# Local-attention layers: merged VectorE and GpSimd products, an earlier clamp, and a new order of steps

## The diff under test

VectorE's clamp of the sums of squares is put ahead of the cosine products, and the two cosine products (q and k) become one. A drain follows them now, where one before the clamp served both. GpSimd's four sine products per tile become two. The eviction of the product with v has one reciprocal and one product over both halves of the PSUM buffer, where it had two of each. `ORDER`, the order of the loop and of the segments around it, and `LAST_ORDER`, that of the last segment, have the same steps in another arrangement. The arithmetic is the same.

```diff
--- before.py
+++ after.py
@@ -57,10 +57,10 @@
 
 FIRST_ORDER = ("0000000000000000000000000050000500000050000000000005005000000000000000000000000000000000000000000011"
          "11111111111111")
-ORDER = ("0002000220000000200020020000220320203200302000000000200000033300020003000000002000300030003000000300"
-         "0300400330003000300404000440440011400401200121200000002002000120001102032002010020003200103000200301"
-         "200030300200000030000002003100030103300034303000300300041400004001000410040040404404")
-LAST_ORDER = ("2222222322233222333232333334333344444444222222232222332233233233333433334444444444")
+ORDER = ("0002000220000020002200232000002020300000000030002000200300023200003030200300000030003300403000030000"
+         "3000030030000400000040004004044401400201002120000002002020021012101120002030032031202030000031030200"
+         "300023000000000003000130003010040030000000300030001030130000400040400010401404404404")
+LAST_ORDER = ("2222222322223232333232333334333344444444222222222232323233332233333433334444444444")
 
 
 LOCAL_FRONT = [("qk", 0), ("qk", 1), ("ro", 0), ("rT", 0), ("v", 0), ("qk", 2), ("ro", 1), ("rT", 1), ("qk", 3), ("ro", 2), ("rT", 2),
@@ -547,12 +547,9 @@
                     G.tensor_tensor(lrn[:, t, :], lss[:, t, :], neg_half[:, 0:16], ALU.pow).then_inc(lrn_ready, 1)
 
                     for half in range(2):
-                        for side in range(2):
-                            G.tensor_tensor(
-                                lsq[:, t % 2, side, :, 32 * half:32 * half + 32],
-                                lqk[:, t % 2, side, :, 32 - 32 * half:64 - 32 * half],
-                                rot_s[:, l, t, side, 32 * half:32 * half + 32].unsqueeze(1).broadcast_to([P, LH, 32]),
-                                ALU.mult)
+                        to, of = slice(32 * half, 32 * half + 32), slice(32 - 32 * half, 64 - 32 * half)
+                        G.tensor_tensor(lsq[:, t % 2, :, :, to], lqk[:, t % 2, :, :, of],
+                                        rot_s[:, l, t, :, to].unsqueeze(2).broadcast_to([P, 2, LH, 32]), ALU.mult)
                     pool.drain().then_inc(lsin_ready, 1)
 
             def local(seg, turn, n):
@@ -982,11 +979,10 @@
 
                         dve.wait_ge(lraw_ready, n * 8 + l * 4 + t + 1)
                         V.tensor_reduce(lss[:, t, :], lsq[:, t % 2].rearrange("p s h d -> p (s h) d"), op=ALU.add, axis=AX)
-                        for side in range(2):
-                            V.tensor_tensor(lrs[:, t % 2, side], lqk[:, t % 2, side],
-                                            rot_c[:, l, t, side, :].unsqueeze(1).broadcast_to([P, LH, LD]), ALU.mult)
                         dve.drain()
                         V.tensor_scalar(lss[:, t, :], lss[:, t, :], 1e-24, None, ALU.max).then_inc(lss_ready, 1)
+                        V.tensor_tensor(lrs[:, t % 2], lqk[:, t % 2], rot_c[:, l, t].unsqueeze(2).broadcast_to([P, 2, LH, LD]), ALU.mult)
+                        dve.drain()
                     elif kind == "ro":
                         yield (*L, "ro", t)
                         flat = lambda v: v[:, t % 2].rearrange("p s h d -> p (s h d)")
@@ -1009,14 +1005,12 @@
                         V.tensor_reduce(lneg[:, t, :], o[:].rearrange("p (h k) -> p h k", k=P), op=ALU.max, axis=AX,
                                         negate=True).then_inc(lneg_ready, 1)
                     else:
-                        for m in range(2):
-                            o4 = o[:, 512 * m:512 * m + 4 * (LD + 1)].rearrange("p (h d) -> p h d", d=LD + 1)
-                            V.reciprocal(lrsum[:, 4 * m:4 * m + 4], o4[:, :, LD])
+                        o4 = o[:].rearrange("p (m c) -> p m c", m=2)[:, :, 0:4 * (LD + 1)].rearrange("p m (h d) -> p m h d", d=LD + 1)
+                        inverse = lrsum[:].rearrange("p (m h) -> p m h", m=2)
+                        V.reciprocal(inverse, o4[:, :, :, LD])
                         dve.drain()
-                        for m in range(2):
-                            o4 = o[:, 512 * m:512 * m + 4 * (LD + 1)].rearrange("p (h d) -> p h d", d=LD + 1)
-                            last = V.tensor_tensor(lo[:, 4 * m:4 * m + 4], o4[:, :, 0:LD],
-                                                   lrsum[:, 4 * m:4 * m + 4].unsqueeze(2).broadcast_to([P, 4, LD]), ALU.mult)
+                        last = V.tensor_tensor(lo[:].rearrange("p (m h) d -> p m h d", m=2), o4[:, :, :, 0:LD],
+                                               inverse.unsqueeze(3).broadcast_to([P, 2, 4, LD]), ALU.mult)
                         release(last, *L, "pv", t)
 
             def foot_layer(seg, turn, n, l):
```

## What the kernel has to compute

```python
q = l2norm(q) * qs                      # 8 heads of 64
k = l2norm(k) * ksc
q = q * cos * scale + rotate_half(q) * sin * scale
k = k * cos / scale + rotate_half(k) * sin / scale
...
attn = softmax(where(mask, -max, bq @ bk.T))   # windows of 64, own and previous
out = attn @ bv
x = x + out @ wo                        # then norm, gated gelu feed-forward, residual
```

## Baseline

| what | value |
|---|---|
| time, median of 3 runs | 2535.13 us (2530.96 to 2535.36) |
| profiled execution, own time / span | 2525.76 us / 2524.0 us |
| busy: TensorE, VectorE, ScalarE, GpSimd | 1853.8, 1595.8, 1388.5, 681.1 us |
| 930 to 1230 us of the span, busy of the same | 234.51, 209.08, 178.99, 86.28 us |
| granted clock of TensorE in that stretch | 0.91 |
| last 154 us of the span, busy of TensorE | 87.40 us |

### Profiler output for the unedited kernel

The page is one execution under the profiler, slowest core; times in us unless marked ns, Lnnn a source line. Parts: engine busy times, 40 slices in busy tenths (PEclk is TensorE's granted clock), DMA queues, the critical chain, the costliest instruction groups (busy, mean ns, idle before and its releaser), DMA issues.

```text
span 2524.0 us, 49969 instructions
## 1 busy us (share of the span) xinstructions
PE 1853.8 (73%) x19185; PEld 1133.2 (45%) x19185; DVE 1595.8 (63%) x2771; ACT 1388.5 (55%) x1959; POOL 681.1 (27%) x836
## 2 busy tenths in 40 slices
PE   4637577878787787878687787878687775676555
PEld 2324334545455454535455354535455344443434
DVE  5446657586766857586766857586766853564333
ACT  3516466657575655657475655667475653464333
POOL 1100014142332414142322414142322414232331
PEclk8869798989899998989898998989898997788878
DMA  4000000000000000000000000000000000000000
GB/s 118 1 5 1 1 5 1 2 1 2 10 2 1 1 11 2 2 1 2 10 2 1 1 11 2 2 1 2 11 2 1 1 5 1 1 1 5 1 1 5
DMA packets 20875, 14.77 MB, mean 6 GB/s; under 512 B 6819, under 2 KB 19469, under 8 KB 20621
## 3 DMA queue, kind: packets, MB, share of 16 engines
q1 hardware_dynamic: 20621, 11.32, 1.6%
HBM read 9.21 MB, written 2.10 MB: 4 GB/s over the span
## 4 chain that ended last, share of the span: by engine, by line
PE 49%; DVE 22%; issue 9%; ACT 9%; DVEq 7%; ACTq 2%; POOL 1%; POOLq 1%; DMA 0%; SPq 0%
PE ring L1085 11%; PE ring L1162 7%; DVE neg_max L904 6%; PE ring L1370 4%; ACT fbig L591 4%; PE ring L1293 3%; PE ring L1147 3%; DVEq L996 3%; PE ring L1334 3%; PE ring L1296 3%; PE ring L1350 3%; PE ring L1136 3%; DVE lneg L1009 2%; DVE bbig L998 2%; PE ring L1251 2%
## 5 line engine op out<-in xcount | busy, mean ns | idle before, releaser
L591 ACT ACTIVATE fbig<-ring 128x1024 f32<-128x1024 f32 (+2 forms) x640 | 684.4, 1114 | 170.7 <-PE ring L1085 81.7
L904 DVE TENSOR_REDUCE neg_max<-ring 128x2 f32<-128x1024 f32 x512 | 606.4, 1218 | 200.0 <-PE ring L1126 119.2
L547 POOL TENSOR_TENSOR lrn<-lss,neg_half 128x16 f32<-128x16 f32 x64 | 196.2, 3066 | 454.7 <-DVE lss L989 450.0
L591 ACT ACTIVATE bbig<-ring 128x1024 f32<-128x1024 f32 x192 | 190.0, 1025 | 185.4 <-PE ring L1085 121.0
L1136 PE MATMUL ring<-fbig 59*128 59x512 bf16 (+1 forms) x1024 | 210.5, 428 | 89.9 <-ACT fbig L591 54.6
L1085 PE MATMUL ring<-ident,bbig 128*128 128x128 f32 x585 | 121.5, 372 | 201.3 <-DVE bbig L998 173.3
L1162 PE MATMUL ring<-fbig,v_all 128*32 128x256 f32 x4096 | 253.6, 389 | 9.4 <-ACT fbig L591 7.4
L1147 PE MATMUL ring<-fbig 59*128 59x512 bf16 (+1 forms) x1024 | 195.3, 399 | 63.1 <-DVE neg_max L904 28.7
L591 ACT ACTIVATE lprob<-ring,lneg 128x128 f32<-128x128 f32 x512 | 139.0, 383 | 162.9 <-DVE lneg L1009 162.8
L551 POOL TENSOR_TENSOR bbig<-bbig,rot_s 128x256 f32<-128x256 f32 x256 | 199.9, 811 | 0.0
L493 POOL TENSOR_TENSOR rstd<-mv,neg_half 128x4 f32<-128x4 f32 x48 | 54.8, 1142 | 532.4 <-DVE mv L802 532.4
(11 more groups left out here) (163 smaller groups left out, 3462.2 us busy)
## 6 DMA issues: line engine op xcount, KB each, us to landing
x_next<-in_x SPq DMA_DIRECT2D x8, 256.0 KB, 3.7
out<-yb SPq DMA_DIRECT2D x8, 256.0 KB, 2.8
wl_qkv<-in_wl_qkv SPq DMA_DIRECT2D x1, 1536.0 KB
w<-in_w SPq DMA_DIRECT2D x1, 682.0 KB
rot_c<-in_rot_c SPq DMA_DIRECT2D x2, 256.0 KB
rot_s<-in_rot_s SPq DMA_DIRECT2D x2, 256.0 KB
wl_o<-in_wl_o SPq DMA_DIRECT2D x2, 256.0 KB
fbig<-in_alibi_b SPq DMA_DIRECT2D x1, 256.0 KB, 5.6
```

Source lines behind the costliest of these rows:

```text
L547: G.tensor_tensor(lrn[:, t, :], lss[:, t, :], neg_half[:, 0:16], ALU.pow).then_inc(lrn_ready, 1)
L591: return nc.scalar.activation(dst, src, func, **k)
L904: release(V.tensor_reduce(neg_max[:, g, t, 2 * pr:2 * pr + 2], take(a, "s1", *i)[:].rearrange("p (m s) -> p m s", m=2), op=ALU.max, axis=A ...
```

## On the chip

New time over old: 1.0337, so slower.

The changed kernel took 2617.58 us (median; 2611.3 to 2626.03) against 2533.05 us for the kernel before, measured beside it: a ratio of 1.0337 (95% interval 1.03 to 1.0374), about 85 us slower. The profiled execution spans 2620.1 us; before it was 2524.0.

What follows compares the result with a forecast made beforehand. The prediction saw a woven, in-order schedule of four engines as the bound, not one full engine. Gains of 8 us (VectorE) and 2 (sines), with 0 for the new order, made 10 us and 2524 us, between 2498 and 2548.

Steps and rivals of the forecast that it cites:

- the new order of the six streams: Whole steps of every stream moved against each other on all engines: credited 0 on the mean, about 18 us either way.
- The strongest way to the other side: TensorE's 173.3 us wait for VectorE's last rotation product grows by a seventh (25 us), ending at 2550 us; slower: 0.25.
- 0.10, 0.155 and 0.145 us less per tile: VectorE's merged cosine products, eviction products and reciprocals: together 0.40 us less per tile, 26 us over 64 tiles.
- The step that counted 8 us of VectorE's 21: VectorE's 26 us less 5 for added drains leaves 21; holding 29% of the chain, it counts 8 on the path.
- The up to 3 us credited to GpSimd: Two sine products instead of four and power about 1.4 us earlier: 3 us at most, 2 counted on the path.

## Afterwards

### Why the prediction was wrong

The forecast was 2524 us within 2498 to 2548, faster by 10 us; the measured time was 2617.6 us against 2533.1, slower by 85.

- **Main cause: the new order of steps.** The prediction gave the new order of the six streams "0 on the mean and about 18 us either way". With the operations of before and only the order strings replaced, the kernel took 2646.8 us against 2530.9 (ratio 1.0461); with the new operations and the old strings it took 2531.4 (ratio 1.0005). This is the step that failed: a term called unreadable was given a narrow price, and it measured 116 us. A round of the loop, in which one sequence is finished, hands the four PSUM buffers over 257 times between engines that each keep to the order, and a new string can move any of these handoffs: rounds of 283.3 us became 300.4 us by it alone, 6%.

- **How the order loses time.** In the kernel after, most rounds took 297.0 us against 283.3 before, and about half of the 13.7 us is idle time: TensorE idles 64.6 us of such a round against 58.5. The waits over the whole span show what was traded. Before, TensorE's transposes waited 173.3 us for VectorE's last rotation product. After, that wait is the first line below (us, times, longest); in the others TensorE waits for ScalarE's exponentials of the local softmax, which free a PSUM buffer:

```profile
PE ring L1079 <- DVE bbig L994: 122.9, 39, 10.9
PE ring L1130 <- ACT lprob L588: 54.7, 19, 5.8
...
PE ring L1141 <- ACT lprob L588: 33.0, 13, 4.6
...
PE ring L1079 <- ACT lprob L588: 21.3, 13, 2.2
```

  The waits for the exponentials were these before:

```profile
PE ring L1136 <- ACT lprob L591: 23.3, 6, 3.9
...
PE ring L1085 <- ACT lprob L591: 17.0, 19, 1.1
...
PE ring L1147 <- ACT lprob L591: 9.3, 13, 0.8
```

  So 50 us fewer at the rotation were paid with 59 us more here (109.0 against 49.6), and more elsewhere. The same holds for TensorE's steps in one round, each taken over the shortest duration that it has anywhere in the eight profiles: this excess fell from 15.2 to 4.0 us at the rotation's transposes and rose from 71.4 to 85.0 in all.

- **The other half is TensorE's clock.** In a long round of 297.0 us and the next of 290.1 us of the same kernel, the same products were busy 232.4 and 225.1 us. The granted clock was at 1.2 instead of 2.4 GHz for 68.3 us of the long round and for 51.2 us of the short one; a round before has 51.2 us too. In the dense stretch 85 to 113 us into the round its mean was 0.90 and 1.00, behind a stretch in which TensorE had stood repeatedly. With only the first 55 of the 284 steps of the order back in their old sequence, every round of the profiled execution took 290.0 to 290.2 us, in a settled one the mean clock of that stretch was 1.00, and the kernel took 2599.2 us. The Trainium skill, in "TensorE: Matmul & The Clock Gate", "HAM oscillation — how this bites in real kernels", says that gaps in front of TensorE let it fall back to the slow clock, so that the work behind them starts cold. The trace agrees in so far as the lower level follows stands of TensorE, with 7.3 us of busy time between the two rounds. But the steps with excesses of 6.2, 6.3, 2.3 and 5.1 us ahead of the dense stretch are in both rounds, so what let the clock fall in one of them is not shown.

- **The strongest way to the other side was named wrongly.** The prediction saw a slowdown come, if at all, from TensorE's wait of 173.3 us for VectorE's last rotation product growing by a seventh, to 2550 us in all. That wait shrank by 29%, to 122.9 us, and the order did it: 120.7 us with the new strings alone, 176.4 with the new operations alone. That the order could cost more than the operations save was right; the wait and the size were not. The loss came at other buffers and through the clock.

- **The durations per instruction were about right, but were not savings.** Predicted were 0.10, 0.155 and 0.145 us less per tile for the merged cosine product, the merged product of the eviction and the merged reciprocal; the durations fell by 0.148, 0.146 and 0.127. But successive instructions of VectorE overlap in their durations. By busy time the three merges are worth 4.2, 4.0 and 2.8 us over all 64 tiles, 11.0 in all and not 26. With the new operations in the old order VectorE's busy time fell by 0.7 us per round, where 3.3 was predicted, as its last rotation product also grew there from 1265 to 1367 ns. The round stayed at 283.3 us. The step that counted 8 us of VectorE's 21, by its share of the chain, failed too; a share of the chain is no exchange rate for a cut on that engine.

- **The earlier clamp gave back most of what it won.** It started GpSimd's power 1.2 us sooner behind the sum of squares (1.4 were predicted), and the power then ran beside VectorE's cosine product and took 3.74 us, where most had taken 2.90. The up to 3 us credited to GpSimd were not to be seen with the new operations in the old order.

What stays open: which handoffs make the 6.8 us by which even the short rounds are longer than 283.3, and what decides between the short and the long ones. Moving the scores of one local tile, to take away the largest new stall, moved the stall to the next step (an excess of 6.3 and then 6.4 us) and left the kernel at 2610.1 us, so no single adjacency is shown to carry the loss.

### What to carry to other kernels

When a change brings a new schedule along with cheaper instructions, the schedule is the change: measure it apart (old operations in the new order, new operations in the old), and in a forecast give it a range of several per cent where in-order engines share few buffers. A schedule that removes the longest wait in the table is not yet better: sum the time over the shortest of all steps, and look at the granted clock in the dense stretch behind each cluster of stalls. What a cut of instructions returns depends on the order too: the same merged instructions were worth about 29 us in the new order (2646.8 to 2617.6) and nothing measurable in the old (2530.9 and 2531.4), where the engine's share of the chain had promised 8.

### What the runs showed of the hardware

- **One kernel, two round times.** Identical rounds of one execution took 297.0 and 290.1 us, with 7.3 us between TensorE's busy times and a granted clock of 0.89 and 0.91. What decided it is not shown. With one step of the order moved both kinds came in one execution again, in another mixture, and that kernel's four runs spread from 2598 to 2619 us.

- **VectorE and GpSimd slow each other.** The power on GpSimd reads and writes only 16 elements per partition, and yet its duration depends on what VectorE does. All its instances, before and then after (ns, minimum, median, maximum):

```profile
L547 POOL TENSOR_TENSOR lrn<-lss,neg_half x64: 2898/2902/3859, 386.8 to 2457.8; 128x16 f32<-128x16 f32 x64
```

```profile
L547 POOL TENSOR_TENSOR lrn<-lss,neg_half x64: 3739/3743/3828, 398.9 to 2550.0; 128x16 f32<-128x16 f32 x64
```

  The kernel before already has both durations: the 12 of its 64 powers that begin beside VectorE's sum of the cosine and sine products, which has two SBUF operands, took 3.74 to 3.86 us. The other 52 begin beside a reduction, beside a product with one operand in PSUM, or beside nothing, and took 2.90 to 2.91. After, all 64 begin beside a product or sum of two SBUF operands. So for most tiles 0.84 of the 1.2 us that the earlier clamp won were lost again. The Trainium skill, in "SBUF — State Buffer", "SBUF: two separate sides", says that a VectorE instruction with two SBUF inputs and a GpSimd instruction lock the port pair that they share against each other for a whole instruction. The 0.84 us fit that: the power is issued some 0.2 us into a cosine product of 1.22 us, which reads two SBUF operands.

  The other way round it holds as well. VectorE's last rotation product, before and then after:

```profile
L998 DVE TENSOR_TENSOR bbig<-bbig,lrn x64: 1224/1226/1596, 393.9 to 2469.9; 128x1024 f32<-128x1024 f32 x64
```

```profile
L994 DVE TENSOR_TENSOR bbig<-bbig,lrn x64: 1224/1226/2129, 406.5 to 2565.9; 128x1024 f32<-128x1024 f32 x64
```

  It took 1.59 us in the 7 of 64 cases before in which it began while a sine product ran on GpSimd, 2.12 to 2.13 us in the 13 such cases after, where the merged sine product is nearly twice as long, and 1.22 to 1.23 us in all others. That is the growth of its mean from 1265 to 1408 ns.
